# Attention row maxima from fp32 products of 32 rows, four heads at a time

## The edit

The plain scores are computed from q and k in fp32 as they come from the projection. The columns of the projection weights are left in the order of the heads, so 32 partitions hold four heads of eight features. q is kept in four copies, each multiplied with a mask that leaves one head of every four. One step of i then issues four matmuls of 32 rows, one from each quarter of the partitions, into four PSUM banks, and one maximum instruction reduces all four. The tile `p_scores` takes four banks instead of three, in one copy; the bank of `p_out_turned` is given up, and the turned outputs go through `p_misc`, with the waits that this needs. `k_stack` has one copy instead of two and is loaded one step ahead instead of two.

```diff
-            ("lam", 4 * HD)]
+            ("lam", 4 * HD), ("heads", 4)]
...
-    qk = sb("q_k", [P, 2, T])
+    qkf = sb("q_k", [P, 2, 2, T])
+    qm = sb("q_masked", [P, 2, 4, T])
+    qk = sb("q_k_rest", [P, 2, T])
...
-    ks = sb("k_stack", [KM, 2, SH, T], BF16)
+    ks = sb("k_stack", [KM, SH, T], BF16)
...
-    p_s = [pb(f"p_scores{k}", [P, T]) for k in range(3)]
+    p_s = pb("p_scores", [P, 4, T])
     p_o = pb("p_out", [P, T])
-    p_t = pb("p_out_turned", [P, T])
...
-    def score_tiles(n):
-        return range(5 * n, min(5 * (n + 1), AT))
+    def quartet_at(n, a):
+        i = -(-(4 * n + a) * 4 // 13)
+        return i if i < QT and i * 13 // 4 == 4 * n + a else None
...
         def load(s, b, g):
...
-            sp.wait_ge(pv_done.sem, pv_done.at(s - 2, TJ * (g + 1)))
-            hold(sp)
-            sp.wait_ge(s_ready.sem, s_ready.at(s - 1, TJ * GH * g + 1))
+            sp.wait_ge(pv_done.sem, pv_done.at(s - 1, TJ * (g + 1)))
...
         def project_v(s, b):
             pe.wait_ge(m_done.sem, m_done.at(s, 1))
+            pe.wait_ge(o_comb.sem, o_comb.at(s - 1, 4 * HG - 5))
...
         def score(s, b, i):
-            g, j, h = place(i)
-            if i % (TJ * GH) == 0:
-                pe.wait_ge(stacked[g].sem, stacked[g].at(s))
-            pe.wait_ge(maxed.sem, maxed.at(s, i - 2) if i >= 3 else maxed.at(s - 1))
-            nc.tensor.matmul(p_s[i % 3][:, :], qs[0:KR, b, h, j * P:(j + 1) * P], ks[0:KR, b, h, :],
-                             start=True, stop=True).then_inc(s_ready.sem, 1)
+            j, c = divmod(i, 4)
+            if i == 0:
+                pe.wait_ge(qk_masked.sem, qk_masked.at(s))
+            pe.wait_ge(maxed.sem, maxed.at(s, i))
+            for r in range(4):
+                rows = slice(32 * r, 32 * r + 32)
+                last = nc.tensor.matmul(p_s[:, r, :], qm[rows, b, c, j * P:(j + 1) * P], qkf[rows, b, 1, :],
+                                        start=True, stop=True)
+            last.then_inc(s_ready.sem, 1)
...
         def turn_max(s):
             pe.wait_ge(maxed.sem, maxed.at(s))
             pe.wait_ge(qk_read.sem, qk_read.at(s + 1))
-            pe.wait_ge(ao_read.sem, ao_read.at(s - 2))
+            pe.wait_ge(o_comb.sem, o_comb.at(s - 1, 4 * HG - 9))
...
                 for n in range(BLOCKS):
-                    plain = list(score_tiles(n))
                     for a in range(GH):
                         score_T(s, b, GH * n + a)
-                        for i in plain[a:a + 1]:
-                            score(s + 1, 1 - b, i)
+                        if quartet_at(n, a) is not None:
+                            score(s + 1, 1 - b, quartet_at(n, a))
                         if n >= 1 and a == 1:
                             weigh_values(s, b, n - 1)
                     prepare2(s + 2, b, n)
                     finish(s - 1, n)
-                    if n in (6, 10, 13):
-                        turn_out(s, (6, 10, 13).index(n))
-                    for i in plain[GH:]:
-                        score(s + 1, 1 - b, i)
+                    if n in (7, 11, 14):
+                        turn_out(s, (7, 11, 14).index(n))
                     prepare1(s + 1, 1 - b, n)
...
         def row_max(s, i):
-            g, j, h = place(i)
+            j, c = divmod(i, 4)
             dve.wait_ge(s_ready.sem, s_ready.at(s, i + 1))
...
-            nc.vector.tensor_reduce(mx[:, j, h:h + 1], p_s[i % 3][:, :], AX.X, ALU.max).then_inc(maxed.sem, 1)
+            nc.vector.tensor_reduce(mx[:, j, c::4], p_s[:, :, :], AX.X, ALU.max).then_inc(maxed.sem, 1)
...
+        def mask_q(s, b):
+            pool.wait_ge(qk_read.sem, qk_read.at(s))
+            pool.wait_ge(s_ready.sem, s_ready.at(s - 2))
+            for c in range(4):
+                last = nc.gpsimd.tensor_tensor(qm[:, b, c, :], qkf[:, b, 0, :],
+                                               W("heads")[:, c:c + 1].broadcast_to([P, T]), ALU.mult)
+            last.then_inc(qk_masked.sem, 1)
...
-        def split(s):
-            rest1(s)
+        def split(s, b):
+            rest1(s, b)
+            mask_q(s, b)
             part3(s)
```

More of the change, by code:

```diff
@@ L1166 @@
 AT = BLOCKS * GH
+QT = AT // 4
 LAM_INIT = float(0.8 - 0.6 * np.exp(-0.3 * 12))
 W1_PARTS = [("ident", P), ("wq", D), ("wk", D), ("wv", D), ("wo", D), ("ln_g", 1), ("ln_b", 1),
-            ("lam", 4 * HD)]
+            ("lam", 4 * HD), ("heads", 4)]
 W1_COLS, W1_WIDTH = columns(W1_PARTS)
@@ L1230, in layer1_attention @@
     og = sb("out_heads", [P, TJ * VH, VD])
-    sq = sb("out_square", [P, TJ * VH, VD])
     hm = sb("head_sum", [P, TJ * VH])
@@ L1235, in layer1_attention @@
     ao = sb("att_out", [P, TJ, D])
+    sq = ao[:, :, :].rearrange("p j (h d) -> p (j h) d", d=VD)
     ones = sb("ones", [PARTS, T], BF16)
@@ L1268, in layer1_attention @@
     qk_part3 = signal("gpsimd", "qk_part3")
-    qk_saved = signal("sync", "qk_saved", 32)
+    qk_masked = signal("gpsimd", "qk_masked")
+    qk_saved = signal("sync", "qk_saved", 32 * PARTS)
     stacked = [signal("sync", f"qk_stacked{g}", 16 * 2 * PARTS) for g in range(HG)]
@@ L1272, in layer1_attention @@
     v_read = signal("scalar", "v_read")
-    s_ready = signal("tensor", "s_ready", AT, lead=LEAD + 2)
-    maxed = signal("vector", "maxed", AT, lead=LEAD + 2)
+    s_ready = signal("tensor", "s_ready", QT, lead=LEAD + 2)
+    maxed = signal("vector", "maxed", QT, lead=LEAD + 2)
     m_turned = signal("tensor", "m_turned")
@@ L1335, in save @@
             for c in range(2):
-                sp.dma_start(scratch[b, c].rearrange("k f t -> f k t"), qkp[:, c, :, :])\
-                    .then_inc(qk_saved.sem, 16)
+                for k in range(PARTS):
+                    sp.dma_start(scratch[b, c, k].rearrange("(d h) t -> h d t", h=SH), qkp[:, c, k, :])\
+                        .then_inc(qk_saved.sem, 16)
         def load(s, b, g):
@@ L1353, in load @@
             for k in range(PARTS):
-                sp.dma_start(ks[n * k:n * (k + 1), b, heads, :], k_in[:, heads, :])\
+                sp.dma_start(ks[n * k:n * (k + 1), heads, :], k_in[:, heads, :])\
                     .then_inc(stacked[g].sem, 16)
@@ L1370, in _ @@
         hold(sp)
-        for b in range(2):
-            sp.dma_start(ks[KR:KM, b, :, :], ones[:, :].unsqueeze(1).broadcast_to([PARTS, SH, T]))\
-                .then_inc(ones_set, 16)
+        sp.dma_start(ks[KR:KM, :, :], ones[:, :].unsqueeze(1).broadcast_to([PARTS, SH, T])).then_inc(ones_set, 16)
         save(0, 0)
@@ L1377, in _ @@
         save(1, 1)
-        for g in range(HG):
-            load(1, 1, g)
         stack_max(0, 0)
@@ L1383, in _ @@
                 s = 2 * m + b
+                load(s + 1, 1 - b, 0)
+                load(s + 1, 1 - b, 1)
                 save(s + 2, b)
-                for g in range(HG - 1):
-                    load(s + 2, b, g)
+                load(s + 1, 1 - b, 2)
                 stack_max(s + 1, 1 - b)
-                load(s + 2, b, HG - 1)
+                load(s + 1, 1 - b, 3)
         if out is not None:
@@ L1396, in _ @@
         for g in range(HG):
-            sp.wait_ge(stacked[g].sem, stacked[g].at(NB + 1))
+            sp.wait_ge(stacked[g].sem, stacked[g].at(NB))
         sp.wait_ge(m_stacked.sem, m_stacked.at(NB))
@@ L1411, in x_turn @@
             pe.wait_ge(qk_read.sem, qk_read.at(s - 1))
-            pe.wait_ge(v_read.sem, v_read.at(s - 2))
+            pe.wait_ge(o_comb.sem, o_comb.at(s - 3, 4 * HG - 1))
             for j in range(TJ):
@@ L1454, in score_T @@
                 pe.wait_ge(m_stacked.sem, m_stacked.at(s))
+            if i % (TJ * GH) == 0:
+                pe.wait_ge(stacked[g].sem, stacked[g].at(s))
             pe.wait_ge(exped.sem, exped.at(s, i - 1))
-            nc.tensor.matmul(p_st[i % 2][:, :], ks[:, b, h, j * P:(j + 1) * P], qs[:, b, h, :],
+            nc.tensor.matmul(p_st[i % 2][:, :], ks[:, h, j * P:(j + 1) * P], qs[:, b, h, :],
                              start=True, stop=True).then_inc(st_ready.sem, 1)
@@ L1473, in turn_out @@
             pe.wait_ge(o_read.sem, o_read.at(s, g + 1))
-            pe.wait_ge(o_comb.sem, o_comb.at(s, 4 * g))
+            if g == 0:
+                pe.wait_ge(qk_read.sem, qk_read.at(s + 2))
+            elif g == 1:
+                pe.wait_ge(ao_read.sem, ao_read.at(s - 1))
+            elif g == 2:
+                pe.wait_ge(m_done.sem, m_done.at(s + 1, 1))
+            else:
+                pe.wait_ge(v_read.sem, v_read.at(s + 1))
             for j in range(TJ):
-                last = nc.tensor.transpose(p_t[:, j * P:(j + 1) * P], ot[:, j * P:(j + 1) * P], ident)
+                last = nc.tensor.transpose(p_m[:, j * P:(j + 1) * P], ot[:, j * P:(j + 1) * P], ident)
             last.then_inc(o_turned.sem, 1)
@@ L1481, in turn_heads @@
             if not last_step:
-                pe.wait_ge(qk_read.sem, qk_read.at(s + 3))
+                pe.wait_ge(o_comb.sem, o_comb.at(s + 1, 3))
```

(79 more changed lines are left out.)

## The computation

```python
# L1_attn: H = 8 heads, each with two score maps, so 16 score heads of D = 8 features
q = (x @ Wq).reshape(b, n, 2 * H, D).transpose(0, 2, 1, 3) * D ** (-0.5)
k = (x @ Wk).reshape(b, n, 2 * H, D).transpose(0, 2, 1, 3)
v = (x @ Wv).reshape(b, n, H, 2 * D).transpose(0, 2, 1, 3)
scores = jnp.einsum('bhqd,bhkd->bhqk', q, k)
attn = jax.nn.softmax(scores, axis=-1).reshape(b, H, 2, n, n)
w_diff = attn[:, :, 0] - lam * attn[:, :, 1]
o = jnp.einsum('bhqk,bhkd->bhqd', w_diff, v)
# then a layer norm of each head, and o @ Wo
```

## Baseline

| what | value |
|---|---|
| median of 3 runs | 4457.94 us (4450.4 to 4466.88) |
| the profiled execution's own time | 4446.67 us |
| its span | 4444.9 us |
| stretch 2500 to 3620 us (the attention): TensorE busy | 982.53 us |
| the same stretch: VectorE busy | 911.98 us |
| the same stretch: ScalarE busy | 670.27 us |
| the same stretch: GpSimd busy | 276.95 us |
| the same stretch: granted TensorE clock | 0.90 of full |

### One profiled run, no edit

One profiled execution on the slowest core, in us unless ns is written; L12 is line 12 of the kernel. 1 busy time (PEld: TensorE's weight loads), 2 busy tenths in 40 slices (PEclk: granted clock), 3 DMA queues, 4 the chain that ended last, 5 costly groups with the idle time before them and its releaser, 6 DMA issues. The chain is left out here.

```text
span 4444.9 us, 52813 instructions
## 1 busy us (share of the span) xinstructions
PE 3716.9 (84%) x12614; PEld 1305.1 (29%) x12710; DVE 3507.9 (79%) x5399; ACT 2335.5 (53%) x3576; POOL 2102.2 (47%) x1358
## 2 busy tenths in 40 slices
PE   3877877877878788787877589999999969999999
PEld 1222222222222222222222223333333324444444
DVE  2888888988889888888885278888888857766776
ACT  2665565656665565555663146666666633333332
POOL 2777777777777777777775112222222220000000
PEclk7888888888888888888887679999999979999999
DMA  3111111111111111111111111111111100000000
GB/s 114 56 45 58 62 49 42 58 58 56 42 46 58 63 45 43 59 60 54 41 50 48 72 59 49 39 58 58 54 44 48 58 29 3 8 5 5 5 7 8
DMA packets 104363, 201.81 MB, mean 45 GB/s; under 512 B 7406, under 2 KB 30846, under 8 KB 103710
## 3 DMA queue, kind: packets, MB, share of 16 engines
q1 hardware_dynamic: 104094, 199.47, 12.9%
HBM read 161.22 MB, written 37.29 MB: 45 GB/s over the span
## 5 line engine op out<-in xcount | busy, mean ns | idle before, releaser
L1009 POOL TENSOR_TENSOR state<-state,c_rep 128x1024 f32<-128x1024 f32 x512 | 1220.2, 2389 | 462.1 <-DVE state L854 434.4
L854 DVE TENSOR_TENSOR_SCAN state<-decay,p_drive 128x1024 f32<-128x1024 f32 x512 | 1170.8, 2287 | 57.2 <-DVE p_drive L846 13.7
L687 ACT ACTIVATE decay<-dt_rep,a_neg 128x511 f32<-128x511 f32 x1030 | 671.0, 710 | 347.1 <-DVE state L854 309.4
L1692 DVE TENSOR_REDUCE row_max<-p_scores 128x1 f32<-128x512 f32 x1088 | 683.2, 679 | 138.9 <-PE p_scores L1438 136.9
L1586 ACT ACTIVATE probs_T<-p_scores_T 128x512 f32<-128x512 f32 x1024 | 562.2, 598 | 322.7 <-PE p_scores_T L1456 318.0
L450 PE MATMUL p_y<-state,w 128*32 128x512 f32 x2064 | 636.3, 700 | 84.6 <-DVE p_drive L846 72.5
L846 DVE TENSOR_TENSOR p_drive<-dtu_rep,p_b 128x1024 f32<-128x1024 f32 x512 | 627.3, 1225 | 93.8 <-DMA dtu_rep<-dt_scratch 28.9
L1438 PE MATMUL p_scores<-k_stack,q_stack 72*128 72x512 bf16 x1088 | 441.2, 417 | 35.0 <-DMA q_stack<-q_k_scratch 19.6
L1456 PE MATMUL p_scores_T<-q_stack,k_stack 75*128 75x512 bf16 x1024 | 403.5, 404 | 50.2 <-DMA q_stack<-minus_max_parts 37.9
L439 PE MATMUL p_b<-b_parts,pick_b 128*128 128x512 bf16 x418 | 184.9, 443 | 272.7 <-DVE p_drive L846 260.0
L2165 ACT ACTIVATE gated<-p_gate 128x512 f32<-128x512 f32 x272 | 162.4, 597 | 408.2 <-PE p_gate L2077 403.3
(11 more groups left out here) (231 smaller groups left out, 4815.5 us busy)
## 6 DMA issues: line engine op xcount, KB each, us to landing
c_rep<-c_scratch SPq DMA_DIRECT2D x136, 256.0 KB
dt_rep<-dt_scratch SPq DMA_DIRECT2D x132, 256.0 KB
dtu_rep<-dt_scratch SPq DMA_DIRECT2D x132, 256.0 KB
k_stack<-q_k_scratch SPq DMA_DIRECT2D x216, 96.0 KB
q_stack<-q_k_scratch SPq DMA_DIRECT2D x216, 96.0 KB
dt_scratch<-dt_dtu SPq DMA_DIRECT2D x34, 512.0 KB, 5.4
q_k_scratch<-q_k_parts SPq DMA_DIRECT2D x36, 384.0 KB, 2.8
w<-w_in SPq DMA_DIRECT2D x1, 4456.0 KB, 14.1
```

Of the source, the lines that this page charges most:

```text
L687: nc.scalar.activation(dA[:, i % RA, 1:], dt_rep[:, k % 2, i % 2, 1:], ACT.Exp, scale=a_neg[:, i:i + 1]).then_inc(decayed.sem, 1)
L854: nc.vector.tensor_tensor_scan(flat(pair(hs, j)), flat(pair(dA, j)), flat(p_dr[:, :, :]), 0.0, ALU.mult, ALU.add).then_inc(scanned.sem, 1)
L1009: nc.gpsimd.tensor_tensor(pair(hs, j), pair(hs, j), crep[:, j % NG0, :].unsqueeze(1).broadcast_to([P, 2, T]), ALU.mult)\
L1692: nc.vector.tensor_reduce(mx[:, j, h:h + 1], p_s[i % 3][:, :], AX.X, ALU.max).then_inc(maxed.sem, 1)
```

## A guess before measuring

The prediction took the attention's row maxima to set the pace, with TensorE and VectorE taking turns: sixteen turns of 3.9 us against 53 us, plus about half a microsecond, ten microseconds over 16 steps, gave 4620 us, between 4500 and 4770.

## On the chip

Slower: a run takes 3.6% more time than it did.

| | before | after |
|---|---|---|
| median | 4454.17 us (4446.01 to 4466.88, 4 runs) | 4615.68 us (4610.97 to 4621.15, 4 runs) |
| ratio, with 95% interval | | 1.036 (1.0332 to 1.0389) |
| the profiled execution's own time | 4446.67 us | 4621.15 us |
| its span | 4444.9 us | 4619.3 us |

The change makes the kernel 161.5 us slower by the medians; the median of before now holds a fourth execution, of 4446.01 us. First the groups of the page after the change that do the new work, with the columns: line, engine, operation and shapes, count | busy us, mean ns of one | idle time of the engine before them and what ended most of it.

A forecast was written before the change was run, and what follows sets the result against it.

The forecast's parts named there:

- A turn of 3.7 us at best and 3.9 as a rule: Attention: each quartet costs maximum 2.3, product 1.07, hand-overs 0.2 and 0.1, 3.7 us; other TensorE work makes it 3.9.
- 9.4 us more a step for the stretch: Row maxima of a step: sixteen quartets at 3.9 us take 62.4 us against about 53 before.
- Four row groups overlap: Plain score products: four fp32 products in row groups overlap like four column groups, 1.07 us; otherwise over 5000 us, held unlikely.
- The maximum over four banks: VectorE's row maxima: one instruction over four banks takes 0.68 + 3 x 0.54 = 2.3 us, four separate ones 2.47.
- The end of a step: Last maximum to the next step's first transposed tile: stays near 9.5 us, plus about half a microsecond for `p_misc` waits.
- The sum: Whole kernel: ten microseconds more a step over 16 steps of the attention, 160 us.
- The other side: Attention: the turn-taking gap is far smaller, VectorE's saved work shows in full, 3 us a step, 4410 us; faster: 0.08.

The follow-up runs named there:

- spread turns: Kernel before with one wait changed: the first product of every three waits for all three banks' maxima, instruction order kept; 4743.15 us, 1.0639 of the kernel before.

## Looking back

### Why the prediction was right about the direction and the size, and where its terms were off

**The main cause.** The prediction's core was that one set of four banks forces TensorE and VectorE to take turns, since no product can start before the maximum over the same four banks is done. The runs show that, and it is the main cause of the 161.5 us. Each quartet costs its four products (1.21 us to the start of the maximum), the maximum (2.29) and a short hand-over, 3.55 us together; the stretch in which a step's maxima are found grows from 51.7 to 58.9 us. It isn't the clock: where the granted clock over a stretch was 0.94 in both kernels, the stretch took 51.60 us before and 59.79 after. With half of the product left out a turn shrank by 0.42 us and the kernel took 4528.45 us; with half of the maximum left out it shrank by 1.06 us and the kernel took 4450.18 us, as fast as the kernel before. At the shortest turns both engines' parts count in full, as they do only in a sum; in the mean turn the maximum counts for about half (the stretch fell by 9.0 us for 17 us less of maxima), as TensorE's other work takes over. And in the kernel before, with its bf16 products issued three at a time, the wait that has three free banks filled and emptied in turns cost, alone, 90 us (4492.44 to 4582.64 us).

**A turn of 3.7 us at best and 3.9 as a rule.** This was the forecast. Measured are 3.55 at best and (58.9 - 2.29) / 15 = 3.77 as the mean. The step was right in kind, 0.13 us too dear for each quartet. The extra over the best comes where projections and VectorE's small work stand in the way, as was said, and from a lower clock at the start of a step. Over the first 11.8 us of a stretch of maxima the granted clock was 0.85 to 0.86 in four steps, whose stretches took 58.2 to 58.3 us; in two others it was 0.81 and 0.64, and the stretches took 59.8 and 61.4 us. The forecast of 9.4 us more a step for the stretch was 2.2 too high.

**Four row groups overlap.** This was an assumption, taken from four column groups at 1.07 us. It held: four products in four row groups released their maximum 1.21 us after their start, and a single fp32 product of 128 rows and 512 columns released its copy after 1.06 us (from 3006.53 to 3007.59). TensorE's next product starts 1.07 us after the start of the four (3008.79 to 3009.86) and 0.86 after that of the single one (3006.53 to 3007.39), so four one after another would take 4 x 0.86 = 3.4 us, an estimate, which is 3.2 times as long. The Trainium skill, "TensorE: Matmul & The Clock Gate", section "Packing small matmuls — row/col tiling", puts four products of 32 rows and 512 columns at 3.07 times the rate of one at a time; this trace agrees in kind, for fp32, with 3.2 by the estimate.

**The maximum over four banks.** Predicted were 2.3 us, as 0.68 and three times 0.54; measured are 2.292. No row ahead of the prediction had the 0.54 us for a further bank; the lengths over four full and four half banks, 2.292 and 1.226 us, give 0.53. The whole is about the length of four separate maxima on end (2.47), so the instruction count bought little, 60 us of VectorE's busy time over the whole kernel, all of it in an engine that then idled. The Trainium skill, "TensorEngine Tiling (Array Packing)", section "PSUM Bottleneck", warns that tiling speeds up TensorE but not the reading of PSUM; the trace agrees, as the reading is 2.29 of each 3.55 us.

**The end of a step.** This is the step that failed. The forecast left the way from the last maximum to the next step as it was, plus half a microsecond for the new waits on the shared bank. Measured are 3.0 us more from the last maximum to the split, and the waits on the bank are not what set them. In the timeline the turned maxima are ready well before the split, which stands behind VectorE's own work: the layer norm's statistics, the combination of the turned outputs and a normalisation that waits for GpSimd. From the start of the statistics to the split they took 4.12 us before and take 4.00 after. The last maximum stood inside this work and stands ahead of it now, as four banks are reduced at once and at an earlier place of VectorE's program. The kernel before with its products issued three at a time, which keeps its separate bank, takes 4.5 us there as well. So the 3.0 us are in part work that was counted between the maxima before. With VectorE's order changed, the 4.79 us fell to 3.13, and only there did the turned maxima, which wait for the combination and for TensorE's order, hold the split. That kernel took 4602.97 us, 13 us less where 35 to 50 were expected: of the 1.7 us gained the step kept 0.8. What the bank costs by itself was not tried.

**The start of the attention.** The prediction gave it no term. It costs 20.5 us: in the first step little fills the turns, and the clock is mostly at its lower level (0.55 of full over these maxima, 0.59 before). Thirteen of the 15 turns take 4.51 us, so the first 16 quartets last 68.0 us where 64 bf16 tiles lasted 39.8; 7.7 us come back since the products wait for no stacked parts.

**The sum.** 160 us were forecast and 161.5 measured. That they meet so closely is luck. Two misses cancel, 2.2 us a step too much in the turns and some 2.3 too little behind the last maximum, and the start of the attention was left out. In the profiled executions the difference is 174.4 us; the parts above are those of the profiled ones, 16 x 9.6 + 20.5.

**The other side.** The forecast also named a way to 4410 us, on which VectorE's saved work would show in full. It would have needed turns that cost nothing; the idle time of VectorE ahead of the maxima rose from 138.9 to 328.5 us instead.

### What to carry to other kernels

When several buffers between a producer and a consumer are merged into one so that a single instruction can cover them, price the loop as producer plus consumer plus hand-overs, and compare it with the longer of the two, which it was before. A single instruction over four banks saved little here, 2.29 us against 2.47, as the work is paid by the column. So such a merge should pay only if a second set is left to fill meanwhile, or if the engines are far from the pace of the loop; neither was tried. A merge also moves the last item of the step to another place in each engine's program. Look at what stands between it and the work that depends on it, and ask which of the waits there ends last: here it was VectorE's own order, and not the bank that had been given up.

### What the runs showed of the hardware

Four fp32 products in four row groups with 128 output columns, into four banks, overlap almost wholly at both levels of the clock. From the first start to the instruction that they release it takes 1.21 us at the higher level and 2.15 at the lower, where a single fp32 product of 128 rows and as many columns takes 1.06 and 2.11. A maximum over four banks costs 2.292 us, over half the columns of each 1.226; a straight line through the two gives 0.16 us that are fixed and 0.53 for each 512 columns. The granted clock from 2700 to 3500 us was 0.94 before the change, 0.96 after it, 0.94 with half of the product, 1.00 with half of the maximum, and 0.85 in the kernel before with its products in spread turns. So it didn't go by the length of a turn alone; what sets it was not tested.
